# Two 64x64 joins on alternating column tiles, with three queue entries moved

**Profiler page.** The page is one execution under the profiler, slowest core; times in us unless marked ns, Lnnn a source line. Parts: engine busy times, 40 slices in busy tenths (PEclk is TensorE's granted clock), DMA queues, the critical chain, the costliest instruction groups (busy, mean ns, idle before and its releaser), DMA issues.

```text
span 2048.2 us, 39550 instructions
## 1 busy us (share of the span) xinstructions
PE 1988.1 (97%) x13730; PEld 1699.7 (83%) x13730; DVE 1326.5 (65%) x3001; ACT 906.1 (44%) x2523; POOL 849.1 (41%) x2221
## 2 busy tenths in 40 slices
PE   5799999999999999999999899999999999999999
PEld 4578888888888888888888788888888888887887
DVE  7777877787778787777776446555555454447442
ACT  4565556565555565555555432222233233224221
POOL 2466657676667666666666311000111111111111
PEclk8899999999999999999999999999999999999999
DMA  4144444534445535353543323433333534303441
GB/s 136 42 83 95 93 96 83 96 83 94 82 97 93 100 79 100 84 100 80 103 72 78 85 79 74 91 83 81 79 84 76 132 74 103 72 21 124 154 153 63
DMA packets 388023, 184.26 MB, mean 90 GB/s; under 512 B 249456, under 2 KB 369136, under 8 KB 385776
## 3 DMA queue, kind: packets, MB, share of 16 engines
q1 hardware_dynamic: 354640, 177.73, 38.1%
q10 hardware_dynamic: 33184, 4.01, 1.3%
HBM read 135.26 MB, written 46.40 MB: 89 GB/s over the span
## 4 chain that ended last, share of the span: by engine, by line
PE 68%; issue 11%; POOL 6%; DMA 5%; DVE 5%; ACT 3%; SPq 2%; ACTq 0%; POOLq 0%; DVEq 0%
PE bank L337 17%; PE bank L339 17%; PE bank L338 16%; DMA VT<-v_dram 3%; PE bank L570 2%; PE bank L579 2%; PE bank L549 2%; PE bank L471 2%; POOL V L1781 2%; POOL prod L1779 2%; PE bank L561 2%; PE bank L589 2%; PE bank L530 1%; POOL y_out L1835 1%; PE bank L536 1%
## 5 line engine op out<-in xcount | busy, mean ns | idle before, releaser
L1779 POOL TENSOR_TENSOR prod<-A_in,V 128x60 f32<-128x60 f32 (+24 forms) x992 | 301.6, 304 | 255.1 <-DMA A_in<-a_dram 184.8
L1781 POOL TENSOR_TENSOR V<-V,prod 128x60 f32<-128x60 f32 (+24 forms) x992 | 310.9, 313 | 77.7
L1110 ACT ACTIVATE hid<-bank,bias 128x512 f32<-128x512 f32 x128 | 88.3, 690 | 455.3 <-PE bank L339 453.5
L1825 POOL TENSOR_TENSOR ffn_w_lo<-ffn_raw,ffn_w_hi 128x1024 fp32r<-128x1024 f32 x32 | 77.9, 2436 | 469.1 <-ACT ffn_w_hi L1100 465.2
L1563 DVE TENSOR_TENSOR h_lo<-hid,h_hi 128x512 fp32r<-128x512 f32 x128 | 91.1, 712 | 265.8 <-ACT h_hi L1117 265.8
L1577 DVE SCALAR_TENSOR_TENSOR gate_acc<-bank,rw,gate_acc 128x512 f32<-128x512 f32 x240 | 177.6, 748 | 58.8 <-PE bank L339 58.8
L337 PE MATMUL bank<-ffn_w_hi,h_hi 128*128 128x512 f32 x512 | 199.3, 389 | 1.3 <-DVE h_lo L1563 1.0
L337 PE MATMUL bank<-xn_hi,ffn_w_hi 128*128 128x512 f32 x512 | 200.3, 391 | 0.0
L339 PE MATMUL bank<-xn_hi,ffn_w_lo 128*128 128x512 f32 x512 | 199.2, 389 | 0.0
L338 PE MATMUL bank<-xn_lo,ffn_w_hi 128*128 128x512 f32 x512 | 199.2, 389 | 0.0
L338 PE MATMUL bank<-ffn_w_lo,h_hi 128*128 128x512 f32 x512 | 199.2, 389 | 0.0
(11 more groups left out here) (223 smaller groups left out, 5136.6 us busy)
## 6 DMA issues: line engine op xcount, KB each, us to landing
E<-eg_dram SPq DMA_DIRECT2D x64, 256.0 KB, 8.0
A_in<-a_dram SPq DMA_DIRECT2D x32, 512.0 KB, 4.0
decb<-dec_dram SPq DMA_DIRECT2D x128, 128.0 KB, 4.3
og_dram<-og SPq DMA_DIRECT2D x64, 256.0 KB, 2.2
ffn_raw<-w SPq DMA_DIRECT2D x32, 512.0 KB, 4.1
og_x<-og_dram SPq DMA_DIRECT2D x256, 64.0 KB, 2.7
ogT_dram<-og_y SPq DMA_DIRECT2D x64, 256.0 KB, 2.4
og_in<-ogT_dram SPq DMA_DIRECT2D x16, 1024.0 KB, 5.2
```

The lines of the kernel that those rows point to most:

```text
L1110: act.activation(hid[:, i % 2, :], bank[i % 4][:, :], ACT.Gelu_apprx_tanh, bias=bias1[:, k, f * NF + ft:f * NF + ft + 1]).then_inc(S_["gel ...
L1779: pool.tensor_tensor(prod[:, 0:m, 0:n], column, V[:, vb, 0:m, j:j + 1].to_broadcast([P, m, n]), MUL).then_inc(S_["product"], 1)
L1781: pool.tensor_tensor(V[:, vb, 0:m, j + 1:B32], V[:, vb, 0:m, j + 1:B32], prod[:, 0:m, 0:n], ADD).then_inc(S_["solve_step"], 1)
L1825: pool.tensor_tensor(fw[m, "lo", n % 2][:, :], raw[:, i % 2, :], fw[m, "hi", n % 2][:, :].bitcast(f32), SUB).then_inc(S_["ffn_lo"], 1)
```

**Starting point.**

- median of 3 runs: 2048.39 us (2046.71 to 2049.08)
- span of the profiled execution: 2048.2 us
- TensorE (PE) matmul busy: 1988.1 us, 97%
- VectorE (DVE) busy: 1326.5 us, 65%
- ScalarE (ACT) busy: 906.1 us, 44%
- GpSimd (POOL) busy: 849.1 us, 41%
- line 530 (y64), first and last start: 113.8 us, 1159.2 us
- line 536 (z64), 512 pieces: median 218 ns each, overlapping
- GpSimd's elimination, lines 1779 and 1781: 301.6 us and 310.9 us, 992 each
- load of A_in, issue to landing: 4.0 us, 512 KB
- load of E, issue to landing: 8.0 us, 256 KB, two a block

**Reference program.**

```python
xn = _layernorm(x)                              # x: 1 x 2048 x 512
q, k, v = split(silu(causal_conv(xn @ W_qkv, 4 taps)))   # 8 key heads, 16 value heads of 128
q, k = l2norm(q) / sqrt(128), l2norm(k)
beta, g = sigmoid(xn @ W_b), -exp(A_log) * softplus(xn @ W_a + dt_bias)
def step(S, t):                                 # one token after the other
    S = S * exp(g_t)
    v_adj = (v_t - k_t @ S) * beta_t
    S = S + outer(k_t, v_adj)
    return S, q_t @ S
o = scan(step, S0=0)
s = (rmsnorm(o) * norm_weight * silu(xn @ W_z)) @ W_out
sel = top_k(sum_tokens(xn @ gate_w.T), 2)
y = sum_k(softmax(logits[:, sel])_k * (gelu(xn @ w1[sel_k] + b1) @ w2[sel_k] + b2))
out = x + s * silu(y)
```

**Patch.** The 8 matmuls of each 64x64 join wrote 64 columns each of one PSUM bank, all on the same 64 partitions. Now the first four matrices go to the same partitions as before and the other four to the other 64 partitions of the bank, one of each in turn, in the same 256 columns. ScalarE copies each result in two copies of 64x256 elements where it made one of 64x512. On VectorE, `diagonal(st - 1)` (three transposes that wait for the inverse's load) now stands ahead of `convolve(st + 1, "q")`. In SyncE's queue the two loads of E (`load_growth`) now stand ahead of the store of the inverse's second set of rows (`store_inverse`) and of the load of A_in (`load_blocks`); `load_inverse` comes after them as before.

```diff
--- before.py
+++ after.py
@@ -526,14 +526,20 @@
 
             def join_y64(b):
                 pe.wait_ge(S_["z32"], b + 1)
-                for ch in range(NCH):
-                    r = pe.matmul(bank[LA][64:128, ch * 64:(ch + 1) * 64], Cn(b, ch)[0:64, 64:128], V64[0:64, ch, :], start=True, stop=True)
+                for n in range(NCH // 2):
+                    at = slice(n * 64, (n + 1) * 64)
+                    for half, rows in enumerate((slice(64, 128), slice(0, 64))):
+                        ch = half * NCH // 2 + n
+                        r = pe.matmul(bank[LA][rows, at], Cn(b, ch)[0:64, 64:128], V64[0:64, ch, :], start=True, stop=True)
                 r.then_inc(S_["lev_y64"], 1)
 
             def join_z64(b):
                 pe.wait_ge(S_["y64"], b + 1)
-                for ch in range(NCH):
-                    r = pe.matmul(bank[LB][0:64, ch * 64:(ch + 1) * 64], Y64[64:128, ch, :], VT[64:128, b % 2, ch, 64:128], start=True, stop=True)
+                for n in range(NCH // 2):
+                    at = slice(n * 64, (n + 1) * 64)
+                    for half, rows in enumerate((slice(0, 64), slice(64, 128))):
+                        ch = half * NCH // 2 + n
+                        r = pe.matmul(bank[LB][rows, at], Y64[64:128, ch, :], VT[64:128, b % 2, ch, 64:128], start=True, stop=True)
                 r.then_inc(S_["lev_z64"], 1)
 
             def chain_keys(b, i):
@@ -960,11 +966,13 @@
                 act.wait_ge(S_["lev_y64"], b + 1)
                 if b:
                     act.wait_ge(S_["lev_z64"], b)
-                act.copy(Y64[64:128, :, :], bank[LA][64:128, :].rearrange("p (c t) -> p c t", c=NCH)).then_inc(S_["y64"], 1)
+                act.copy(Y64[64:128, 0:NCH // 2, :], bank[LA][64:128, 0:256].rearrange("p (c t) -> p c t", c=NCH // 2))
+                act.copy(Y64[64:128, NCH // 2:NCH, :], bank[LA][0:64, 0:256].rearrange("p (c t) -> p c t", c=NCH // 2)).then_inc(S_["y64"], 1)
 
             def put_z64(b):
                 act.wait_ge(S_["lev_z64"], b + 1)
-                act.copy(VT[0:64, b % 2, :, 64:128], bank[LB][0:64, :].rearrange("p (c t) -> p c t", c=NCH)).then_inc(S_["inv"], 1)
+                act.copy(VT[0:64, b % 2, 0:NCH // 2, 64:128], bank[LB][0:64, 0:256].rearrange("p (c t) -> p c t", c=NCH // 2))
+                act.copy(VT[0:64, b % 2, NCH // 2:NCH, 64:128], bank[LB][64:128, 0:256].rearrange("p (c t) -> p c t", c=NCH // 2)).then_inc(S_["inv"], 1)
 
             def chain_U(b, i):
                 n = CPS * b + i
@@ -1527,10 +1535,10 @@
                     scan(st + 1, 1)
                 if chain:
                     chain_S(st - 2, 2)
+                if turned:
+                    diagonal(st - 1)
                 if ahead:
                     convolve(st + 1, "q")
-                if turned:
-                    diagonal(st - 1)
 
                 if st == 2:
                     router_weights()
@@ -1971,14 +1979,14 @@
                         load_part((group + 1) * len(PARTS) + n)
                 if now:
                     store_blocks(st, (0, 1))
-                if turned:
-                    store_inverse(st - 1, (0, 1))
-
-                if now:
-                    load_blocks(st)
                 if ahead:
                     load_growth(st + 1, 0)
                     load_growth(st + 1, 1)
+                if turned:
+                    store_inverse(st - 1, (0, 1))
+
+                if now:
+                    load_blocks(st)
                 if turned:
                     load_inverse(st - 1)
                 if now and st and st % NSB == 0:
```

More of the change, by code:

```diff
@@ L1973, in attention_step @@
                     store_blocks(st, (0, 1))
+                if ahead:
+                    load_growth(st + 1, 0)
+                    load_growth(st + 1, 1)
                 if turned:
@@ L1978, in attention_step @@
                     load_blocks(st)
-                if ahead:
-                    load_growth(st + 1, 0)
-                    load_growth(st + 1, 1)
                 if turned:
```

**Estimate beforehand.** TensorE was taken to bound the attention stage, only just, at about 33.7 us a block. Shorter joins would save 33 us, 20 were taken back for limits, giving 2035 us; range 2012 to 2060 us.

**Outcome.** New time over old: 1.0219, so slower.

The changed kernel takes 2092.81 us (2091.75 to 2096.53), the kernel before, beside it on the same chip, 2048.73 us. The ratio is 1.0219 (95% interval 1.0204 to 1.0235): slower by 44 us, where 2035 us was forecast.

A forecast was written before the change was run, and what follows sets the result against it.

The forecast's parts named there:

- this loop as nearly as long as TensorE's work: GpSimd's elimination in the attention stage: waits 5.7 us a block for A_in, works or waits on small things the other 28.
- may land a little later: SyncE's queue: A_in's load, now behind the loads of E, might be delayed; no size of its own given.
- 20 us taken back from the gain: Attention stage: allowance against the 33 us saving, for GpSimd's loop, later A_in, ScalarE's extra copies and the diagonal's turn.
- The joins: 64x64 joins on TensorE: 1.07 us each to some 0.55, saving 1.04 us a block, 33 us in all.
- the forecast's strongest way to a slower kernel: Late inverse stalls VectorE some 2 us before the convolution; TensorE waits for R: 2078 us, half 2060; slower 0.30.

**Why the prediction was wrong.**

**The main cause.** In SyncE's queue the change puts two loads of E, 512 KB, ahead of the load of A_in, the blocks that GpSimd eliminates next. A_in then lands 7.3 us after its issue in place of 4.0, and GpSimd waits 277.4 us for it over 32 blocks where it waited 184.8. With this move alone, and nothing else of the change, the kernel took 2093.80 us; with the whole change 2092.81; before 2048.73. It is not the only trap in the change: with E put back and the rest kept, the kernel took 2103.86 us, by the early turn, as told below. With the short joins the early turn is enough for a loss, the move of E is so by itself, and to undo one of the two alone wins nothing back.

**Why it isn't hidden.** GpSimd's elimination is a closed loop: A_in has one buffer, its next load is issued only after the last step of the block before, and the next elimination waits for it to land. A block took 33.6 us, of which GpSimd waited 5.8 for A_in and 1.3 for VectorE's variance; the rest was its own work and the small gaps in it. In the changed kernel 2.9 us more go to A_in, the 1.3 us are used up and the steps themselves take 0.4 us less (V and prod, busy 612.5 us before, 600.7 after), in sum 1.2 us of the 1.34 us that a block grew. With only one of the two loads of E moved, A_in landed after 5.4 us, the slack took it, and the time stayed at 2048.77 us.

**What the prediction said of it.** It named this loop as nearly as long as TensorE's work, and it named the loads of E going ahead of A_in; then it put the delay down as "may land a little later" and gave it no time of its own, only a share in 20 us taken back from the gain for this and the turn together. That term of the sum failed: it was mis-sized. The delay was 3.3 us a block, and it didn't take back part of a gain but made a loss of 44 us. The chain of waits before, with GpSimd at 6% and TensorE at 68%, doesn't contradict it: a loop with 1.3 us of slack in 33.6 hardly shows on the chain until the slack is gone.

**The joins** were costed well and valued badly. 0.52 us was forecast for each, 0.46 came (1.07 us to 0.61), so matmuls on different column tiles do overlap. The Trainium skill, page "TensorEngine Tiling (Array Packing)", section "Key Properties", says that different tiles can load weights and multiply in parallel; the traces agree, with 0.61 us for eight pairs. But with the joins alone the kernel took 2042.37 against 2050.19 us: 8 of 29 us. TensorE's idle time rose by 9.8 us from 100 to 1,150 us, and the store of the inverse waited for the elimination in 27 blocks, not 12: TensorE has come up against what the other engines deliver. It isn't GpSimd's own pace alone, as GpSimd still waited 39.2 us for VectorE's variance (40.8 before); which wait holds back the other 21 us stays open. With the loads of E moved the short joins are worth nothing: 2094.08 us with them and 2093.80 without.

**The diagonal's turn** was the forecast's strongest way to a slower kernel, by a stall of VectorE ahead of the convolution, to 2078 us (half of its 30 us would be 2063 us, not the 2060 that it put as the end of its range). The mechanism is real, and larger than said: with the loads of E in their old place and short joins, the early turn took the kernel from 2042.37 to 2103.86 us, since VectorE waited 72.3 us for the inverse (12.5 without it) and TensorE waited 42.9 us for R (about 1 without it). But it isn't what made this kernel slower: with the turn put back in the changed kernel it took 2094.08 us. The move of the loads disarms it. The inverse's loads are now issued after E has landed, land in 1.9 us in place of 7.8, and VectorE, later by GpSimd's loop anyway, waits only 19.6 us. So the kernel is slower as this rival said, but by another cause: that the outcome lies on its side is luck.

**A second path that was not foreseen.** In the trace of the changed kernel the late elimination reaches TensorE through ScalarE's queue: the store of the inverse there waits for the elimination's last step, and `silu` and the copy of U wait behind it (151.1 us), and TensorE for U (41.2 and 37.3 us). That is one way by which one engine's loop stops the others; no run took this path away, so what it costs by itself stays open.

**What to carry to other kernels.**

Before a DMA is moved ahead of another in the same queue, look for what waits on the one that is now behind, and how much earlier the one in front can start: here two loads of E with 3.9 us of head start delayed A_in by 3.3 us, and with 1.2 us of it by 5.9. If that is a closed loop with one buffer, most of the landing time beyond its slack is paid once an iteration, here 1.4 of 2.2 us for the second load. An engine with a few per cent of the chain can still be the next bound: compare its period (work, plus waits it can't avoid) with the step's before costing a saving elsewhere. Put a wait on a DMA as late in an engine's program as its consumer allows, and judge such moves one by one and together, since here two that cost 44 us and, with short joins, 61 us by themselves cost 44 together.

**What was not expected of the hardware.**

A 512 KB load's time from issue to landing followed what stood ahead of it in its queue, and how long ago that was issued: 4.0 us with the loads of E after it, 5.4 with one of them 2.4 us ahead, 7.3 to 7.6 with both, the first some 3.9 us ahead, and 9.9 with both, the first 1.2 us ahead. Counted from the first load of E the last two are nearly one number, 11.0 and 11.3 us.

The delay is not confined to the queue of E. The stores of the inverse, 32 KB each, took 6.5 us to land in SyncE's queue, behind E, where they took 1.9; and in ScalarE's queue, which holds no load of E, 6.8 us where they took 2.2. To put the store in the other queue did not keep it clear of E. SyncE waited 159.4 us in 30 blocks for the inverse's stores to land, 3.2 us in 5 before.

The Trainium skill, page "DMA: Bandwidth & Descriptors", section "Queues, rings and completion order", says that descriptors of one ring are consumed in order, and that completion need not be in the order of issue. The first agrees with A_in's 7.3 us behind E against 4.0 ahead of it, though the delayed store in ScalarE's queue shows that order within one queue is not all of it. The second agrees as well: in the changed kernel stores of the inverse landed 30 times ahead of a load of E issued before them, and with E between the store and A_in loads of VT landed 47 times ahead of the A_in issued before them.
